# Two-adapter layer kernel: B products of two tiles issued as a pair in every second period, x turned three tiles ahead

## What was changed

In an even period n TensorE makes the B products of tiles n+1 and n+2 one after the other, in odd periods from 3 on none; period 1 still makes that of tile 2. `b_raw`, `xt` and `bx_t` get two buffers, and the B result two places in PSUM. x of tile n+3 is turned in period n, behind `gated_t`. VectorE's order in a period becomes: fold of the tiles just made, experts, `x1_lo`, split of the turned gate, x, B, A. In period 1 the fold ends ahead of `a_lo` and of x, which stay there ahead of the experts. `turn_gated` moves from 6 matmuls into part 2 to 18 matmuls into part 1.

```diff
-        b_raw = sb("b_raw", [P, C, SQ])
+        b_raw = sb("b_raw", [P, 2, C, SQ])
-        xt = sb("xt", [P, C, P])
+        xt = sb("xt", [P, 2, C, P])
-        bx_t = sb("bx_t", [P, P], F32R)
+        bx_t = sb("bx_t", [P, 2, P], F32R)
...
+        def part_at(m):
+            return BX_PART[0 if m < 2 else m % 2]
+        def bx_tiles(n):
+            if n == 1:
+                return (2,)
+            return tuple(m for m in (n + 1, n + 2) if n % 2 == 0 and m < T)
+        def bx_made(n):
+            return 2 + sum(len(bx_tiles(k)) for k in range(1, n + 1))
...
             def turn_gated(n):
                 pe.wait_ge(gate_step, GATE * (n + 1))
-                if n + 1 < T:
-                    pe.wait_ge(bx_step, bx_count(n + 2))
+                pe.wait_ge(bx_step, bx_count(bx_made(n)))
...
             for n in range(1, T):                      # TensorE
-                if n + 1 < T:
-                    make_bx(n + 1)
+                for m in bx_tiles(n):
+                    make_bx(m)
                 pe.wait_ge(x1_lo_ready, HB * (n + 1))
                 make_part(n, 0, 0, K3).then_inc(h_psum, 1)
                 if n + 1 < T:
                     add_l0(n + 1)
-                make_part(n, 1, 0, K3)
-                make_part(n, 2, 0, 6)
+                make_part(n, 1, 0, 18)
                 turn_gated(n)
-                make_part(n, 2, 6, 18)
+                make_part(n, 1, 18, K3)
+                make_part(n, 2, 0, 12)
                 pe.wait_ge(gt_ready, 2 * (n + 1))
                 add_lora(0)
                 add_lora(1)
-                make_part(n, 2, 18, K3)
+                make_part(n, 2, 12, K3)
                 add_lora(2)
...
             for n in range(1, T):                      # ScalarE
-                if n + 1 < T:
-                    swap_part(n + 1)
-                    pair_part(n + 1)
+                for m in bx_tiles(n):
+                    swap_part(m, bx_made(n))
+                    pair_part(m)
                 if n == 1:
                     a_hi_part(2)
-                if n + 2 < T:
-                    xt_part(n + 2)
+                    xt_part(3)
                 exp_part(n)
                 if n + 1 < T:
                     x1_hi_part(n + 1)
+                if n + 3 < T:
+                    xt_part(n + 3)
                 for part in range(NP):
                     out_part(n, part)
...
             for n in range(1, T):                      # VectorE
-                if n + 1 < T:
-                    bx_half_part(n + 1)
+                for m in bx_tiles(n):
+                    bx_half_part(m)
+                    bx_rest(m)
                 if n == 1:
                     a_lo_part(2)
-                if n + 2 < T:
-                    xT_part(n + 2)
-                if n + 1 < T:
-                    bx_rest(n + 1)
+                    xT_part(3)
                 choose_experts(n)
                 weigh_experts(n)
-                if n + 2 < T:
-                    bT_part(n + 2)
-                gated_t_part(n)
                 if n + 1 < T:
                     x1_lo_part(n + 1)
+                gated_t_part(n)
+                if n + 3 < T:
+                    xT_part(n + 3)
+                if n == 1:
+                    bT_part(3)
+                if n + 3 < T:
+                    bT_part(n + 3)
                 if n + 2 < T:
                     aT_part(n + 2)
```

More of the change, by code:

```diff
@@ L130, in two_adapter_layers @@
         GT = B[:, 2 * P:3 * P]
-        BX_PART, BX_SUM = B[:, 0:P], B[:, P:2 * P]
+        BX_PART, BX_SUM = (B[:, 0:P], B[:, P:2 * P]), B[:, P:2 * P]
         IDS = (O[0][:, 0:NB], O[2][:, 0:NB])
@@ L353, in make_bx @@
                         c = r * NQ + g
-                        mm = pe.matmul(BX_PART[g * SQ:(g + 1) * SQ, :], b_raw[:, c, :], xt[:, c, :],
+                        mm = pe.matmul(part_at(m)[g * SQ:(g + 1) * SQ, :], b_raw[:, m % 2, c, :], xt[:, m % 2, c, :],
                                        start=(r == 0), stop=(r == C // NQ - 1))
@@ L371, in add_l0 @@
                         d = (h * CB + c) * P
-                        mm = pe.matmul(X[m % 2][h][:, c * P:(c + 1) * P], a_t[:, d:d + P], bx_t[:, :],
+                        mm = pe.matmul(X[m % 2][h][:, c * P:(c + 1) * P], a_t[:, d:d + P], bx_t[:, m % 2, :],
                                        start=False, stop=True, skip_group_check=True)
@@ L577, in xt_half @@
             def xt_half(m, h):
-                if m > 0:
-                    act.wait_ge(bx_psum, m)
+                if m > 1:
+                    act.wait_ge(bx_psum, m - 1)
                 if m < 2:
@@ L583, in xt_half @@
                     act.wait_ge(xT_ready, HB * (m - 2) + h + 1)
-                nc.scalar.copy(xt[:, chunks(h), :], bank_chunks(X[m % 2][h])).then_inc(xt_ready, 1)
+                nc.scalar.copy(xt[:, m % 2, chunks(h), :], bank_chunks(X[m % 2][h])).then_inc(xt_ready, 1)
             def xt_part(m):
@@ L588, in xt_part, with swap_part @@
                     xt_half(m, h)
-            def swap_part(m):
-                act.wait_ge(bx_psum, m + 1)
+            def swap_part(m, made):
+                act.wait_ge(bx_psum, made)
                 if m > 2:
@@ L595, in swap_part @@
                     nc.scalar.copy(bx_swap[Q * v:Q * v + Q, :],
-                                   BX_PART[Q - Q * v:P - Q * v, :]).then_inc(swap_ready, 1)
+                                   part_at(m)[Q - Q * v:P - Q * v, :]).then_inc(swap_ready, 1)
             def pair_part(m):
@@ L720, in bT_part @@
                 dve.wait_ge(b_loaded[m % 2], 16 * uses(m))
-                if m > 0:
-                    dve.wait_ge(bx_psum, m)
-                nc.vector.transpose(b_raw[:, :, :], b_in[:, m % 2, :].rearrange("p (j k) -> p k j", k=C))\
+                if m > 1:
+                    dve.wait_ge(bx_psum, m - 1)
+                nc.vector.transpose(b_raw[:, m % 2, :, :], b_in[:, m % 2, :].rearrange("p (j k) -> p k j", k=C))\
                     .then_inc(bT_ready, 1)
@@ L738, in bx_own_part @@
                     dve.wait_ge(bx_sum_psum, m)
-                nc.vector.tensor_tensor(bx_own[:, :], BX_PART, own[:, :], ALU.mult).then_inc(bx_step, 1)
+                nc.vector.tensor_tensor(bx_own[:, :], part_at(m), own[:, :], ALU.mult).then_inc(bx_step, 1)
             def bx_part(m):
@@ L744, in bx_part @@
                 dve.wait_ge(bx_step, bx_count(m) + 2)
-                if m > 0:
-                    dve.wait_ge(l0_psum, HB * m)
-                nc.vector.scalar_tensor_tensor(bx_t[:, :], bx_hi[:, :], minus_odd[:, :], BX_SUM,
+                nc.vector.scalar_tensor_tensor(bx_t[:, m % 2, :], bx_hi[:, :], minus_odd[:, :], BX_SUM,
                                                ALU.mult, ALU.add).then_inc(bx_step, 1)
@@ L751, in bx_half_part @@
                 dve.wait_ge(swap_ready, 2 * (m - 1))
-                nc.vector.tensor_tensor(bx_half[:, :], BX_PART, bx_swap[:, :], ALU.add).then_inc(bx_step, 1)
+                nc.vector.tensor_tensor(bx_half[:, :], part_at(m), bx_swap[:, :], ALU.add).then_inc(bx_step, 1)
             def bx_rest(m):
@@ L765, in bx_rest @@
                 after(4)
-                dve.wait_ge(l0_psum, HB * m)
-                nc.vector.scalar_tensor_tensor(bx_t[:, :], bx_hi[:, :], minus_odd[:, :], bx_own[:, :],
+                dve.wait_ge(l0_psum, HB * (m - 1))
+                nc.vector.scalar_tensor_tensor(bx_t[:, m % 2, :], bx_hi[:, :], minus_odd[:, :], bx_own[:, :],
                                                ALU.mult, ALU.add).then_inc(bx_step, 1)
```

## The program it belongs to

```python
def L0(x, A, B, ids):                    # x (64, 64, 1024), rank 16, 64 adapters
    Bx = einsum('bni,bri->bnr', x, B[ids])
    return einsum('bnr,bor->bno', Bx, A[ids])
def L1(x, lang, W, Wr, A, B):            # 8 experts, rank 16, top 2
    base = einsum('btd,od->bto', x, W)
    logits = einsum('btd,ed->bte', x, Wr)    # + 5.0 at the row's language
    topw, topi = top_k(logits, 2); gates = one_hot(topi) * softmax(topw), summed
    h = einsum('btd,erd->bter', x, A)
    return base + 2.0 * einsum('bter,bte,eor->bto', h, gates, B)
x = x + L0(x, ...)
x = x + L1(x, ...)
```

## Baseline

| | before |
|---|---|
| median of 3 runs | 544.13 us (544.03 to 545.87) |
| span of the profiled execution | 544.8 us |
| TensorE matmul busy | 529.6 us (97%) |
| TensorE weight load busy | 479.9 us (88%) |
| VectorE busy | 329.5 us (60%) |
| ScalarE busy | 213.9 us (39%) |
| GpSimd busy | 174.6 us (32%) |
| chain that ended last: TensorE's share | 90% |

### One profiled run, no edit

One profiled execution on the slowest core, in us unless ns is written; L12 is line 12 of the kernel. 1 busy time (PEld: TensorE's weight loads), 2 busy tenths in 40 slices (PEclk: granted clock), 3 DMA queues, 4 the chain that ended last, 5 costly groups with the idle time before them and its releaser, 6 DMA issues.

```text
span 544.8 us, 9381 instructions
## 1 busy us (share of the span) xinstructions
PE 529.6 (97%) x3500; PEld 479.9 (88%) x3500; DVE 329.5 (60%) x829; ACT 213.9 (39%) x493; POOL 174.6 (32%) x162
## 2 busy tenths in 40 slices
PE   6897999999999999999999999999999999999997
PEld 5786998888999888899988889998888999888897
DVE  3888465666566566655656655565665557566421
ACT  4645234443333444333344433334443333444211
POOL 6462033332223333222333322233332223331100
PEclk9999799999999999999999999999999999999999
DMA  8933244422434442243444223344422434421101
GB/s 334 305 98 93 73 126 125 127 79 90 123 89 127 125 126 85 86 121 91 123 125 127 83 89 119 92 122 126 126 84 88 120 95 119 126 87 40 40 39 40
DMA packets 30865, 60.42 MB, mean 111 GB/s; under 512 B 4316, under 2 KB 20060, under 8 KB 30820
## 3 DMA queue, kind: packets, MB, share of 16 engines
q1 hardware_dynamic: 24144, 38.81, 23.3%
q0 software_dynamic: 6656, 20.98, 12.7%
q10 hardware_dynamic: 20, 0.03, 0.0%
HBM read 43.02 MB, written 16.78 MB: 110 GB/s over the span
## 4 chain that ended last, share of the span: by engine, by line
PE 90%; DVE 6%; DMA 2%; issue 1%; ACT 0%; another core or an unknown queue 0%; ACTq 0%; DVEq 0%
PE o_bank L453 73%; PE o_bank L467 8%; PE x_bank L372 5%; PE b_bank L354 3%; DVE w_lo L687 1%; DMA b_in<-in_L_cond_B_dram,b_run 1%; DVE a_raw L730 1%; DVE x_bank L712 1%; PE b_bank L342 1%; DMA ids<-in_itok_B_dram 0%; DVE x_lo L687 0%; DVE top_no L792 0%; PE b_bank L362 0%; DVE lb_t L702 0%; DVE b_raw L723 0%
## 5 line engine op out<-in xcount | busy, mean ns | idle before, releaser
L453 PE MATMUL o_bank<-w_hi,x_hi 128*128 128x512 f32 (+1 forms) x744 | 260.5, 350 | 0.0
L453 PE MATMUL o_bank<-w_hi,x_lo 128*128 128x512 f32 (+1 forms) x744 | 253.4, 341 | 0.0
L453 PE MATMUL o_bank<-w_lo,x_hi 128*128 128x512 f32 (+1 forms) x744 | 252.9, 340 | 0.0
L283 POOL TENSOR_TENSOR a_t<-a_raw,a_t 64x1024 fp32r<-64x1024 f32 x30 | 72.2, 2408 | 292.8 <-ACT a_t L575 292.8
L453 PEld LDWEIGHTS o_bank<-w_hi,x_hi 128*128 128x128 f32 x744 | 140.9, 189 | 15.8 <-issue 5.7
L453 PEld LDWEIGHTS o_bank<-w_hi,x_lo 128*128 128x128 f32 x744 | 140.6, 189 | 10.9
L453 PEld LDWEIGHTS o_bank<-w_lo,x_hi 128*128 128x128 f32 x744 | 141.0, 190 | 9.9
L626 ACT COPY out_sb<-o_bank 128x324 f32<-128x324 f32 (+1 forms) x96 | 40.0, 446 | 221.1 <-PE o_bank L467 221.1
L712 DVE STREAM_TRANSPOSE x_bank<-x_in 128x512 f32<-128x512 f32 x60 | 69.3, 1204 | 0.2
L258 POOL DMA_INDIRECT a_in<-in_L_cond_A_dram,a_run x64 | 62.6, 978 | 19.2 <-issue 19.2
L730 DVE STREAM_TRANSPOSE a_raw<-a_in 128x1024 f32<-128x1024 f32 x32 | 65.2, 2038 | 0.0
(11 more groups left out here) (102 smaller groups left out, 438.0 us busy)
## 6 DMA issues: line engine op xcount, KB each, us to landing
out_dram<-out_sb SPq DMA_DIRECT2D x31, 512.0 KB, 2.6
x_in<-in_x_dram SPq DMA_DIRECT2D x120, 128.0 KB
w_in<-in_L_cond_W_dram SPq DMA_DIRECT2D x6, 512.0 KB, 12.5
x_in<-in_x_dram SPq DMA_DIRECT2D x2, 512.0 KB
out_sb<-in_L_cond_W_dram SPq DMA_DIRECT2D x2, 512.0 KB, 14.3
a_in<-in_L_cond_A_dram,a_run POOLq DMA_INDIRECT x64
w_in<-in_L_cond_A_dram SPq DMA_DIRECT2D x1, 512.0 KB, 4.4
b_in<-in_L_cond_B_dram,b_run POOLq DMA_INDIRECT x32
```

The lines of the kernel that those rows point to most:

```text
L283: nc.gpsimd.tensor_tensor(lower, a_raw[Q:P, :], lower.bitcast(F32), ALU.subtract).then_inc(a_lo_ready, 1)
L453: mm = pe.matmul(O[part][:, 0:hi - lo], xs[:, n % 2, c, :], w[:, c, lo:hi], start=(k == 0), stop=(k == K3 - 1), skip_group_check=True)
```

## Timing with the edit

The edit saved 1.6% of the run time.

| | before | after |
|---|---|---|
| median | 544.8 us (544.03 to 545.87, 4 runs) | 535.87 us (535.63 to 536.66, 4 runs) |
| ratio, 95% interval | | 0.9836 (0.9824 to 0.9847) |
| span of the profiled execution | 544.8 us | 533.8 us |
| mean granted TensorE clock in it | 0.991 | 0.997 |
| TensorE matmul busy | 529.6 us | 522.1 us |

The profiled executions differ by 11.0 us. A measured time is 1.8 us longer than the span of the same execution (535.63 us and 533.8 us for the profiled one after), so the span of 544.8 us before stands for some 546.6 us and not for the median that it happens to equal: the traced execution was slower than the four runs of the table, and some 0.5% above the first median of 544.13 us, not within 0.2% of it.

What follows compares the result with a forecast made beforehand. The prediction took TensorE, busy 97% of the span, to bound the loop. It summed 544.1 - 5.5 (pairs) - 1 (period 1) + 2 (new waits) = 539.7 us and said 540.0, 8 times in 10 between 537.0 and 544.0 us.

Steps and rivals of the forecast that it cites:

- the term for period 1: Period 1: TensorE's 3.1 us wait for bx_t shrinks, but a_lo and the later experts then bind; 1 us gained.
- the term for new waits: Even periods: VectorE folds two tiles ahead of the experts, so TensorE waits 0.15 us in each of 14 periods; 2 us lost.
- The pairs: Loop: the second B product of a pair costs 0.38 us alone, saving about 0.39 us in each of 14 pairs; 5.5 us.
- The strongest way to the other side: Even turns: second fold 0.6 us later than estimated, TensorE waits 0.6 us at each of 14, 8 us; time about 546 us.

## Review

### Why the prediction was right or wrong

The direction and the two sources of the gain were right; the time, 540.0 us with a range of 537.0 to 544.0, was not: the kernel took 535.87 us where it took 544.8 before, a ratio of 0.9836 (0.9824 to 0.9847). The step that failed is the term for period 1, the loop's first pass, counted at 1 us and worth 4.97; a second, smaller one is the term for new waits, counted at 2 us and worth 0.3. The sum as printed gives 539.6 us; its 539.7 follows with the terms unrounded (5.46 and 2.1).

The main cause of the outcome is two gains of about equal size. In period 1 VectorE now folds the B product of tile 2 ahead of two longer jobs (a_lo, 1.22 us, and the turn of x, some 2.2 us), so that TensorE no longer stands still there and its clock no longer falls: 4.97 us between the profiled executions. In the loop, two B products share one passage into and out of the 32-column tiles: 4.45 us. Each was shown by itself. With period 1's order alone changed, the kernel before fell from 545.79 to 539.8 us. With the pairing alone undone the changed kernel rose from 535.87 to 540.08 us, and with period 1's order alone undone to 539.72 us; these two rises are uncertain by about 1 us, as the kernel before was 1.0 us slower beside those runs (545.79 us) than beside the changed kernel's (544.8 us).

**The pairs: right, and slightly too large.** The prediction took from the idle weight loader (0.19 and 0.20 us on either side of a product) that the second product of a pair would cost its 0.38 us of loads alone, and counted 0.39 us for each of 14 pairs, 5.5 us. Measured: two periods went from 31.76 to 31.41 us, so 0.35 us a pair and 4.9 us, with about 0.4 us given back in period 2 and at the end. The second product cost 0.42 us. With the pairing undone the periods were 15.85 to 15.89 us again, with all else left changed. The Trainium skill, "TensorEngine Tiling (Array Packing)", section "Key Properties", says that changing the tiling mode drains TensorE; the trace agrees, with 0.20 us of idle weight loading at each passage, single or paired.

**Period 1: the step that failed.** The prediction counted 1 us for period 1: it let the recorded 3.1 us wait of TensorE for `bx_t`, the folded B product, shrink, but charged the work put behind it (a_lo and the later experts) with the other 2 us. It was worth 4.97 us, for two reasons.

First, the price of the wait was mis-sized. The row said 3.08 us and was read as the whole price. Behind that wait the granted clock stood at 0.50 from 54 to 60 us, with 324-column matmuls 0.27 us apart in place of 0.15. When the wait was filled with 21 matmuls that nobody uses, the clock stayed at 1.00 and the kernel fell from 545.79 to 543.24 us. Period 1 was 22.29 us long with the wait, 19.56 with the wait filled, and 16.31 with only VectorE's order of period 1 changed and so without the wait: about 3.25 us for the delay and 2.73 us for the clock. The Trainium skill, "TensorE: Matmul & The Clock Gate", section "What's actually happening", says that a lower clock is the default and that activity releases it; the trace agrees, with 0.50 behind the standstill and 1.00 behind the filler. The half clock does not last as long in every execution: three of nine runs of the kernel before had a mean clock of 0.996, which leaves some 4 us at half clock in the whole span (an estimate from that mean and a span of 543 us), where the profiled execution had some 6 us behind the wait alone.

Second, the new waits were overrated. Only one of them came, 0.80 us for `gated` at the turn of the gate. The layer-0 A product waited for no `bx_t` and only some 0.15 us for a_lo, by its start (0.38 us behind the matmul ahead of it, where 0.23 is usual). The period is 1.0 us longer than with only VectorE's order of period 1 changed (17.32 against 16.31 us), not 2.

**The even periods: the second step that failed.** In even periods VectorE folds two tiles before it picks the experts and makes `gated`, which TensorE then turns. The prediction placed the experts at 7.9 us and `gated` at 10.2 us behind the due start of the pair of B products, and the turn at 10.3 us, and still counted 0.15 us of wait in each of 14 periods, 2 us, though by its own figures `gated` was ready first. The times were right: in the period whose pair was due at 311.58 us, the experts started at 319.54 (8.0), `gated` ended at 321.75 (10.2) and the turn started at 321.92 (10.3). The wait was not: the turn's weight load started 0.05 us behind `gated`, and the turn came 0.15 us after the matmul ahead of it, as in the loop of the kernel before. Of the even turns only that of period 2 waited, for 0.26 us. From period 4 on `gated` ended 0.12 to 0.19 us ahead of the turn, and that was enough. The strongest way to the other side, 0.6 us at every even turn, did not come about; nothing here shows how much later `gated` could be.

**Not in the prediction: the set-up.** The profiled execution after reached the end of tile 0 at 42.51 us, the one before at 44.09. The prediction put this stretch at nothing. Part of the 1.58 us is one wait of TensorE for `bx_own` in the set-up, 1.33 us before and 0.20 after; but two kernels with the same set-up as before (period 1's order alone, and the wait filled) waited only 0.46 and 0.49 us there, so most of that is a difference between executions. The three profiled kernels with doubled buffers finished tile 0 at 42.5 to 42.6 us, the three without at 43.5 to 44.1, so about 1 us may belong to the change; which of the doubled buffers or loosened waits would bring it was not tried, and its cause stays open.

Added up, the profiled executions differ by 4.97 us in period 1, 4.45 in the loop and 1.58 in the set-up, 11.0 us in all; the medians differ by 8.9. The 2.1 us between are due to which executions were profiled: the one before took some 546.6 us (its span of 544.8 and the 1.8 us by which a time exceeds its span), 1.8 above the median, and the one after 535.63 us, 0.24 below. So the terms of the two traces are about a quarter larger than what the medians show.

### What to carry to other kernels

A single wait of a few microseconds on TensorE is to be priced with the granted clock of the stretch behind it: here 3.25 us of delay cost another 2.73 us at half clock, in windows that look fully busy. So look through the start of a pipeline, where the order made for the steady loop leaves a long wait, before tuning the loop. Products in another tile shape are worth grouping, 0.35 us for each passage saved here, as long as the work behind the group is ready by the time TensorE asks for it; here 0.12 to 0.19 us ahead of the matmul that needs it sufficed.

### What was not expected of the hardware

- Adding 21 matmuls of 324 columns (3.25 us in the records) in the place of a wait made the kernel 2.6 us faster, as TensorE's clock stayed at 1.00 where it had been 0.50.
- Over nine runs the kernel before ranged from 544.52 to 547.07 us. The kernel with period 1's order alone changed, which has no such wait, ranged over only 0.7 us in four runs (539.34 to 540.01), and its run with a mean clock of 0.993 was no slower (539.73 us) than the two at 1.00 (539.87 and 540.01). So the mean clock of a span does not tell by itself what the half clock costs.
